# Early q and k, a reordered guess loop and early final sums in a two-step top-p attention graph layer

### What does this kernel compute?

```python
# x, adj: (4096, 128), (4096, 4096); D_ATTN = 64, STEPS = 2, TOP_P = 0.9
def top_p_attention(X, W1, W2, W3):
    q = X @ W1.T @ W2.T
    k = X @ W3.T
    probs = softmax(q @ k.T, axis=-1)
    # keep, in each row, the largest probabilities until 0.9 of the mass is reached
    A = probs * mask
    return A / maximum(A.sum(-1, keepdims=True), 1e-12)

X = maximum(layernorm(x), 0.0)
R = adj + eye(N); R = R / R.sum(-1, keepdims=True)
Z, Xf, Xa = zeros_like(X), X, X
for n in range(STEPS):
    A = top_p_attention(Xa, W1, W2, W3)
    Xf = R @ Xf
    Xa = A @ Xa
    Z = Z + Xf @ U1[n].T + Xa @ U2[n].T
h = X + Z
out = x + (h - mean(h)) / sqrt(var(h) + LN_EPS) * ln_g + ln_b
```

### Which lines change?

In step 1, q and k of a group come from one product with the two weights side by side (wqk). Its first five groups are built in step 0, after tile 30 and ahead of the turning of tile 31, from a second copy of xa that is loaded earlier into a free buffer; the last two tiles are read from `fin`. GpSimd makes tile 1's first guess ahead of tile 0's second, and the first guess is split (`shape_of`). In step 1, the second count of tile t + 1 stands ahead of the exponential of tile t + 2, and the last guess ahead of the next first guess. At the end ScalarE sums and squares 28 tiles of z, ahead of the turning of tile 31, in place of VectorE.

```diff
@@ order of the loads (sync), step 0 and step 1
+                    if step == 1 and p == PAIRS - 2:
+                        sp.wait_ge(turn_full, fill_of_turn(1, NT - BUFS) + NB)
+                        sp.wait_ge(stored, stored_before(1, PAIRS - 3))
+                        sp.dma_start(z_early[:, 0:EARLY - 2, :], z_dram[:, 0:EARLY - 2, :]).then_inc(z_early_loaded, 16)
...
+                    if step == 0 and p == PAIRS - 1:
+                        sp.wait_ge(turn_full, fill_of_turn(0, NT - BUFS) + NB)
+                        sp.wait_ge(stored, stored_before(0, PAIRS - 2))
+                        sp.dma_start(xa_again[:, 0:(MOST - 2) * D],
+                                     xa_dram[:, 0:MOST - 2, :].rearrange("p t d -> p (t d)")).then_inc(again_most, 16)
@@ tensor
+                    if step == 1 and g == 0:
+                        pe.wait_ge(again_most, 16)
+                        pe.wait_ge(turn_free, fill_of_turn(0, NT - 1))
...
+                    if step == 1 and g == BEFORE_LAST:
                         pe.wait_ge(turn_free, FILLS)
                     if step == 1 and g == NB - 1:
-                        pe.wait_ge(xa_last_loaded, 16)
+                        pe.wait_ge(again_pair, 16)
+                        pe.wait_ge(fin_ready, 4 * PAIRS)
@@
+                if n >= NB:
+                    pe.matmul(ps_logits[:, n % 2, 0:BANK], wqk[:].rearrange("p a b -> p (a b)"), x_turned(n), start=True,
+                              stop=True).then_inc(qk_ready, 1)
+                    return
@@
                 for f in range(NB):
                     att_of_fill(step, NT - 2, f)
+                if step == 0:
+                    build_qk(1, range(BEFORE_LAST))
+                    pe.wait_ge(xt_copied, NB + BEFORE_LAST)
                 turn(step, NT - 1, lambda f: att_of_fill(step, NT - 1, f))
@@ scalar
+                    if step == 1 and g < BEFORE_LAST:
+                        keys, part = keys_of(g)
+                        act.activation(q_sb[DA:2 * DA, cols], ps_logits[0:DA, i, 0:BANK], ACT.Copy).then_inc(q_twice, 1)
+                        act.activation(keys, ps_logits[DA:2 * DA, i, 0:BANK], ACT.Copy, accum_out=part).then_inc(k_copied, 1)
@@
+            def sums_of(tiles):
...
+                for tile in tiles:
+                    act.activation(unused[:, bass.ts(tile, D)], z_early[:, tile, :], ACT.Copy,
+                                   accum_out=stat[:, 0, tile:tile + 1]).then_inc(z_summed, 1)
+            def squares_of(tiles):
+                act.wait_ge(z_mean_ready, 1)
+                for tile in tiles:
+                    act.activation(unused[:, bass.ts(tile, D)], z_early[:, tile, :], ACT.Square, bias=stat[:, 1, tile:tile + 1],
+                                   accum_out=stat[:, 5, tile:tile + 1]).then_inc(z_squared, 1)
@@
+                    if step == 1 and t + 1 < NT:
+                        count_again(step, t + 1)
                     if t + 2 < NT:
                         exp_of(step, t + 2)
                     if step == 0:
                         sum_rows(t)
-                    if step == 1 and t + 1 < NT:
-                        count_again(step, t + 1)
                     if step == 1 and t + 2 < NT:
                         evaluate(step, t + 2)
+                    if step == 1 and t == NT - 2:
+                        sums_of(range(EARLY - 2))
...
+                if step == 0:
+                    build_qk(1, range(BEFORE_LAST))
+                if step == 1:
+                    sums_of(range(EARLY - 2, EARLY))
+                    squares_of(range(EARLY))
+                    root(0)
                 take_turned(step, NT - 1)
@@ gpsimd
-                first_guess(step, 0)
+                for t in range(2):
+                    shape_of(step, t)
+                    first_guess(step, t)
                 next_guess(step, 0)
                 if step == 1:
                     last_guess(step, 0)
-                first_guess(step, 1)
-                if step == 1:
                     next_guess(step, 1)
@@
                     if t + 2 < NT:
-                        first_guess(step, t + 2)
+                        shape_of(step, t + 2)
                     if step == 1 and t + 1 < NT:
                         last_guess(step, t + 1)
+                    if t + 2 < NT:
+                        first_guess(step, t + 2)
                     if step == 1 and t + 2 < NT:
                         next_guess(step, t + 2)
                 add_z(step, PAIRS - 2)
+                if step == 1:
+                    early = slice(0, EARLY)
+                    pool.wait_ge(z_summed, EARLY)
+                    pool.tensor_scalar(stat[:, 1, early], stat[:, 0, early], -1.0 / D, None, mul).then_inc(z_mean_ready, 1)
+                    pool.wait_ge(z_squared, EARLY)
+                    pool.tensor_scalar(stat[:, 2, early], stat[:, 5, early], 1.0 / D, LN_EPS, mul, add).then_inc(final_var, 1)
@@ vector
                 if half == 0:
-                    dve.wait_ge(z_early_loaded, 16)
+                    dve.wait_ge(z_squared, EARLY)
...
+                    link(dve.tensor_tensor(z, z, over_rows(stat[:, 1, tiles]), ALU.add))
                 else:
                     dve.wait_ge(z_ready, STEPS * PAIRS)
-                link(dve.tensor_reduce(stat[:, 0, tiles], z, AX.X, ALU.add))
...
+                    link(dve.tensor_reduce(stat[:, 0, tiles], z, AX.X, ALU.add))
```

More of the change, by code:

```diff
@@ L88, in program @@
         q_top, xa_top = (ap.bitcast(BF16)[:, 1::2] for ap in (q_sb[:], xa[:].rearrange("p t d -> p (t d)")))
+        xa_again = bufs[:, 0, 0:NT * D]
+        again_top = bufs[:, 0, :].bitcast(BF16)[:, 1::2]
         warm = sb("warm", [P, 1])
@@ L94, in program @@
         z_base = fin[:, 0, :, D:2 * D]
+        fin_top = fin[:].rearrange("p b t d -> p (b t d)").bitcast(BF16)[:, 1::2]
         z_pair = sb("z_pair", [P, 2, D])
@@ L99, in program @@
         wk2 = sb("wk2", [D, 2, DA])
+        wqk = sb("wqk", [D, 2, DA])
         u_eye = sb("u_eye", [D, 2, 2 * D])
@@ L165, in program, with x_turned @@
         halves = (slice(0, DA), slice(DA, 2 * DA))
+        BEFORE_LAST = 5
+        gram_sum = ps_adj[:, 2 * P:2 * P + D]
+        def x_turned(n):
+            return x_t[n % 2] if n < NB else bufs[:, 1, bass.ts(n % 2, BANK)]
         def keys_of(g):
@@ L173, in program @@
         loaded_u = sem("loaded_u")
+        q_twice = sem("q_twice")
+        again_most = sem("again_most")
+        again_pair = sem("again_pair")
         centred = sem("centred")
@@ L239, in program @@
         x_out_loaded = sem("x_out_loaded")
+        z_pair_loaded = sem("z_pair_loaded")
+        z_summed = sem("z_summed")
+        z_mean_ready = sem("z_mean_ready")
+        z_squared = sem("z_squared")
         final_var = sem("final_var")
@@ L256, in fill_of_finish @@
             return fill_of_turn(step, min(2 * p + 2, NT - 1)) + NB
-        guess_order = ([(0, t, m) for t in range(NT) for m in range(GUESSES[0])] +
-                       [(1, 0, 0), (1, 0, 1), (1, 0, 2), (1, 1, 0), (1, 1, 1)] +
-                       [(1, t + late, m) for t in range(NT) for late, m in ((2, 0), (1, 2), (2, 1)) if t + late < NT])
+        guess_order = ([(0, 0, 0), (0, 1, 0), (0, 0, 1)] +
+                       [(0, t + late, m) for t in range(NT) for late, m in ((1, 1), (2, 0)) if t + late < NT] +
+                       [(1, 0, 0), (1, 1, 0), (1, 0, 1), (1, 0, 2), (1, 1, 1)] +
+                       [(1, t + late, m) for t in range(NT) for late, m in ((1, 2), (2, 0), (2, 1)) if t + late < NT])
         guess_count = {one: i + 1 for i, one in enumerate(guess_order)}
@@ L302, in load_base @@
                     sp.wait_ge(z_ready, PAIRS + p)
+                else:
+                    sp.wait_ge(xt_ready, STEPS * NB)
+                    sp.wait_ge(gram_ready, STEPS)
                 sp.dma_start(z_base, rows(z_dram, p)).then_inc(z_base_loaded, 16)
@@ L323, in _ @@
                         load_adj(step, p + 2, range(AB))
+                    if step == 1 and p == PAIRS - 2:
+                        sp.wait_ge(turn_full, fill_of_turn(1, NT - BUFS) + NB)
+                        sp.wait_ge(stored, stored_before(1, PAIRS - 3))
+                        sp.dma_start(z_early[:, 0:EARLY - 2, :], z_dram[:, 0:EARLY - 2, :]).then_inc(z_early_loaded, 16)
+                    if step == 1 and p == PAIRS - 1:
+                        sp.wait_ge(stored, stored_before(1, PAIRS - 2))
+                        sp.dma_start(z_early[:, EARLY - 2:EARLY, :], z_dram[:, EARLY - 2:EARLY, :]).then_inc(z_pair_loaded, 16)
+                    if step == 0 and p == PAIRS - 1:
[3 more added lines that the diff above has]
+                                     xa_dram[:, 0:MOST - 2, :].rearrange("p t d -> p (t d)")).then_inc(again_most, 16)
                     if p > 0 and (step == 0 or p < PAIRS - 1):
@@ L333, in _ @@
                     sp.wait_ge(stored, stored_before(0, PAIRS - 1))
```

(115 more changed lines are left out.)

### What does the profiler show before the change?

The page is one execution under the profiler, slowest core; times in us unless marked ns, Lnnn a source line. Parts: engine busy times, 40 slices in busy tenths (PEclk is TensorE's granted clock), DMA queues, the critical chain, the costliest instruction groups (busy, mean ns, idle before and its releaser), DMA issues.

```text
span 1935.0 us, 25962 instructions
## 1 busy us (share of the span) xinstructions
PE 1606.3 (83%) x8028; PEld 1194.9 (62%) x8028; DVE 1687.0 (87%) x3998; ACT 1376.8 (71%) x1555; POOL 1212.0 (63%) x2426
## 2 busy tenths in 40 slices
PE   6789999899999899986839939776997799799973
PEld 3467777676767677775326727554765576576763
DVE  6799999899999999982638989999988988999888
ACT  4488888688888788881458728665886687687851
POOL 0466666466666466650268838765887688788861
PEclk9889999899999999997869969987998899899986
DMA  6255555454555455534022202221222222122212
GB/s 230 88 175 175 183 183 183 133 177 171 177 172 181 141 181 183 184 138 147 1 87 91 93 0 93 94 87 40 93 77 76 90 91 94 58 95 77 89 71 77
DMA packets 67240, 231.08 MB, mean 119 GB/s; under 512 B 6672, under 2 KB 28368, under 8 KB 62160
## 3 DMA queue, kind: packets, MB, share of 16 engines
q1 hardware_dynamic: 61824, 161.50, 25.6%
q10 hardware_dynamic: 5200, 67.29, 9.3%
HBM read 216.45 MB, written 12.32 MB: 118 GB/s over the span
## 4 chain that ended last, share of the span: by engine, by line
PE 28%; POOL 26%; DVE 25%; issue 11%; ACT 8%; ACTq 1%; DMA 1%; DVEq 1%; POOLq 0%
PE ps_adj L482 9%; PE ps_turn L458 6%; PE ps_att L469 5%; DVE small L1097 4%; PE ps_logits L434 4%; POOL g L873 4%; DVE bufs L1053 3%; DVE below L1091 3%; ACT probs_t L668 2%; DVE bufs L1254 2%; POOL g L916 2%; PE ps_logits L423 2%; ACT unused L646 1%; DVE window L1112 1%; DVE small L1111 1%
## 5 line engine op out<-in xcount | busy, mean ns | idle before, releaser
L458 PE MATMUL ps_turn<-eye_sb,bufs 128*128 128x128 f32 x2048 | 325.4, 306 | 263.2 <-DVE bufs L1254 196.0
L668 ACT ACTIVATE probs_t<-ps_turn 128x512 f32<-128x512 f32 x512 | 286.6, 597 | 302.5 <-PE ps_turn L458 291.5
L458 PEld LDWEIGHTS ps_turn<-eye_sb,bufs 128*128 128x128 f32 x2048 | 242.4, 153 | 348.5 <-DVE bufs L1254 206.9
L469 PE MATMUL ps_att<-probs_t,xa 128*128 128x256 f32 x1920 | 429.9, 382 | 1.4 <-ACT probs_t L668 1.4
L469 PEld LDWEIGHTS ps_att<-probs_t,xa 128*128 128x128 f32 x1920 | 360.0, 190 | 90.9 <-issue 42.4
L1091 DVE SCALAR_TENSOR_TENSOR below<-bufs,top_of 128x4096 f32<-128x4096 f32 x65 | 291.4, 4484 | 68.8 <-POOLq L920 59.9
L1097 DVE MAX8 small<-below 128x8 f32<-128x256 f32 x1040 | 345.7, 411 | 0.0
L1053 DVE TENSOR_SCALAR_CACHE_REDUCE bufs<-ps_logits 128x1024 f32<-128x1024 f32 x256 | 301.6, 1212 | 14.2 <-PE ps_logits L434 13.2
L1254 DVE SCALAR_TENSOR_TENSOR bufs<-bufs,tests 128x4096 f32<-128x4096 f32 x64 | 286.6, 4478 | 19.1 <-remote 14.0
L434 PE MATMUL ps_logits<-k_sb,q_sb 64*128 64x512 f32 x1024 | 264.1, 633 | 3.3 <-DVE bufs L1053 2.8
L634 ACT ACTIVATE bufs<-bufs,neg_max 128x2048 f32<-128x2048 f32 x128 | 254.6, 1993 | 4.8 <-DVE neg_max L1059 4.8
(11 more groups left out here) (239 smaller groups left out, 2080.4 us busy)
## 6 DMA issues: line engine op xcount, KB each, us to landing
adj_buf<-adj_t SPq DMA_DIRECT2D x256, 512.0 KB, 4.4
xf<-adj ACTq DMA_DIRECT2D x32, 2048.0 KB, 7.6
z_sum<-z_pair SPq DMA_DIRECT2D x30, 128.0 KB, 1.8
xa<-x SPq DMA_DIRECT2D x8, 256.0 KB, 5.4
probs_t<-x SPq DMA_DIRECT2D x1, 2048.0 KB, 11.4
x_shifted<-probs_t SPq DMA_DIRECT2D x1, 2048.0 KB, 6.9
xa_next<-fin SPq DMA_DIRECT2D x16, 128.0 KB, 2.0
xf_next<-fin SPq DMA_DIRECT2D x16, 128.0 KB, 2.1
```

The lines of the kernel that those rows point to most:

```text
L458: mm = pe.transpose(ps_turn[:, f % 2, j * P:(j + 1) * P], bufs[:, buf, blk * P:(blk + 1) * P], eye_sb[:])
L469: mm = pe.matmul(ps_att[:, 0:2 * P], xa[:, j, :], probs_t[:, j, :], start=(j == 0), stop=(j == NT - 1))
L668: act.activation(probs_t[:, 4 * f:4 * f + 4, par * P:(par + 1) * P], ps_turn[:, f % 2, :].rearrange("p (j i) -> p j i", i=P), ACT.Copy).th ...
```

### How fast was the old version?

| what | value |
|---|---|
| time, median of 3 runs | 1935.23 us (1933.74 to 1937.53) |
| profiled execution: its time, its span | 1936.8 us, 1935.0 us |
| granted TensorE clock, share of full | 0.927 |
| busy: PE, DVE, ACT, POOL | 83%, 87%, 71%, 63% |
| tiles of step 1, 985 to 1860 us: DVE, PE, POOL, ACT busy | 780.8, 697.2, 662.8, 633.3 us of 875 |
| one pass of DVE over a tile (L1091, L1254) | 4.5 us |
| one pass of ACT over a tile (L646, L651, L659), half an exponential (L634) | 3.7 us, 2.0 us |
| POOL, 128x1 elements: most operations; two in each tile of step 1 between 1388 and 1440 us | 0.2 to 0.6 us; 4.2 to 4.5 us |

### Faster or slower?

The kernel now needs 4.7% more time.

The changed kernel takes 2027.24 us (median of four runs, 2021.93 to 2031.75), the kernel before 1934.87 us: a ratio of 1.0474, with a 95% interval of 1.0442 to 1.0507. The change costs about 92 us. The profiled execution of the changed kernel spans 2020.1 us, so its trace is 85.1 us longer than that of before.

What follows compares the result with a forecast made beforehand. The prediction took step 1 and its two joints as the path that sets the end. Gains of 15, 10 and 11 us sum to 36 us; with 6 us lost in step 1 it predicted 1905 us, range 1874 to 1942.

Steps and rivals of the forecast that it cites:

- the last term: Loop of step 1: VectorE gets its threshold earlier, but GpSimd is nearly saturated and ScalarE idles before the guess; 6 us lost.
- way to slower: Step 1: first guess meets VectorE's 4.5 us pass in most tiles; 60 us lost, about 1960 us; slower by over 0.2%: 0.17.
- The middle case: Loop of step 1: earlier threshold for VectorE against nearly saturated GpSimd and idle ScalarE, taken as 6 us lost.
- The joint: Between steps 0 and 1: five groups move ahead of tile 31's turning, the xa reload leaves the chain; 15 us gained.
- Tile 1: Step 1, tile 1: its first guess moves into the time in which ScalarE evaluates tile 0; 10 us gained.
- The end: After the last mask: sums and squares go to ScalarE ahead of it, one 3.9 us addition stays; 11 us gained.

### Why was the prediction wrong?

The prediction was faster, 1905 us, the sum of three gains (15, 10 and 11 us) and a loss of 6 us in the loop of step 1. The change measured 2027.24 us. The step that failed is the last term: the tiles of step 1 took 110.4 us more in the traces, though tile 1's gain lies in them too, and against the same kernel with the old order of the loop the loss is 126 us, not 6.

**The main cause.** The new order of the loop in step 1 costs the time: with that order alone taken back the changed kernel took 1901.11 us instead of 2027.24, and put alone into the kernel before it raised the time from 1931.72 us, measured beside it, to 2100.99 us. Before, ScalarE took the exponential of tile t + 2, then the second count of tile t + 1 (3.7 us), and GpSimd made the first guess of t + 2 ahead of the last guess of t + 1. After, the count stands ahead of the exponential, and on GpSimd the last guess (4.3 us in one tile, 1291.36 to 1295.63) stands ahead of the first. So GpSimd's operations between the first guess and its density (the second signal that ScalarE needs) come under two passes of VectorE: 32 of them lasted over 1.5 us, each 4.3 to 4.7 us, against one in the kernel before, and each of ScalarE's 17 waits for the density ends right behind one. Those waits went from 1.9 to 106.9 us, the waits for the guess from 94.7 to 118.7. ScalarE's later work in the same tile, copying the finished pair and the turned tile out of PSUM, comes late by as much, TensorE's turning waits for it, the logits stand behind the turning, and VectorE, which sets the pace, waited 156.4 us for logits instead of 13.2.

**Which order.** GpSimd's order, last guess ahead of the first, is what makes the logits late: with ScalarE's order taken back and GpSimd's kept, the changed kernel took 2183.12 us, and VectorE waited 303.0 us for logits. With GpSimd's taken back and ScalarE's kept it took 1972.85 us, with 13.5 us of waits for logits and 129.8 us for the last guess. Given GpSimd's new order, ScalarE's new order is a help, as it lets the count that the last guess needs come sooner; neither is good against the old pair.

**Was it seen?** In part. The prediction's way to slower described the course of the lateness (the first guess meets VectorE's pass, ScalarE idles 3 us more in twenty tiles, the lateness goes round by turning and logits) and gave it 60 us and a small chance. It had the wrong operations: only two of those up to the guess met a pass, and 32 of those behind it, which the density waits for, did. The wait for the density stood in no term of the sum. It was 6.65 to 6.95 us in 15 tiles, twice the forecast idle time, because VectorE's threshold pass follows its masking pass at once and each holds one operation.

**The middle case.** The 6 us came from balancing VectorE's earlier threshold against ScalarE's idle time. VectorE's wait for the last guess did fall, from 59.9 to 25.2 us, but the 34.7 us were less than a quarter of the new wait for logits. The prediction also called GpSimd nearly saturated; its busy time in the tiles of step 1 is 680 us of 912 before and 680 of 1022 after, so its load did not grow, but the place of its operations changed. Shortening a wait on one engine says little while the order that shortens it delays an engine that serves two others.

**The joint.** 15 us were forecast for building five of the eight groups of q and k in step 0 and for the reload of xa that leaves the chain; the trace shows 22.2 us, and 19.4 us with the old loop order. The last of the eight groups is copied out at 912.60 instead of 934.92. The mechanism was right, the size low: the early groups were to hold up the turning of tile 31 by about 5 us, and TensorE began it at 888.90, 1.9 us after the mask.

**Tile 1.** 10 us were forecast for the first guess of tile 1, made earlier. With the old loop order VectorE's second threshold pass starts 27.6 us earlier than before, 17.1 us of which the first pass already had, so tile 1 gave 10.5 us. The tiles as a whole gave only 5.8 us: part was given back in later tiles.

**The end.** 11 us were forecast for sums and squares made ahead by ScalarE. With the old loop order it is 11.7 us. In the whole change it is 4.4 us, because there ScalarE's squares end 3.5 us past the last mask and it reaches tile 31 7.7 us late, behind a root that waits for GpSimd. With the old loop order all three gains together made the trace 34.6 us shorter, and the median 30.6 us, against the 36 us forecast.

**Left open.** No run keeps the new order and takes VectorE's passes away from GpSimd's operations, so how much of the loss is these long operations and how much the order by itself was not separated. The same holds for the effect of moving two scalings behind the guess, ahead of the density. TensorE's clock fell too: its granted clock in the tiles fell from 0.91 to 0.86 of full, and was 0.91 with the old order. In the tile that it began to turn at 1762.04 us, after it had stood idle for 7.29 us, the granted clock was 0.50, which is 1.2 GHz, for the first 4 us, and the turning took 6.89 us; at full clock, in the kernel before from 1412.35 us, it took 5.2 us. What this adds to the 110 us was not separated.

### What carries over to other kernels?

Before moving a piece of work forward on an in-order engine, ask what it pushes back, and what the later work then meets: here 4.3 us of a last guess, moved ahead, pushed a chain of small GpSimd operations under VectorE's passes, and the lateness came round through three engines. Follow the late engine's next duties, not only the operation that waits: PSUM banks that it empties hold up TensorE, and TensorE's next products hold up VectorE. In a change of several parts, cost each against the schedule that the others leave: the same final sums were worth 11.7 us in one order of the loop and 4.4 us in the other.

### What did the runs show of the hardware?

A GpSimd operation on 128x1 elements takes 0.2 to 0.6 us. When it starts inside a VectorE pass over a tile with two SBUF inputs, it lasts to the end of the pass: 4.62 us beside the 4.47 us masking pass. In the trace of the changed kernel this held for all 114 GpSimd operations that started inside such a pass, at least 0.7 us before its end. Not expected was that one operation can be held through two passes in a row, which is rare (two operations of step 1 lasted over 6 us). In the kernel after, timeline, 1907 to 1917 us:

```profile
1907.93 4.48 DVE L1363 SCALAR_TENSOR_TENSOR bufs<-bufs,tests 128x4096 f32<-128x4096 f32 x1
1909.05 7.81 POOL L971 TENSOR_SCALAR g<-raw,g,point 128x1 f32<-128x1 f32 x1 [1.79 <-ACT point L715]
...
1912.33 4.48 DVE L1200 SCALAR_TENSOR_TENSOR below<-bufs,top_of 128x4096 f32<-128x4096 f32 x1
...
1916.99 3.36 DVE L1206 MAX8 small<-below 128x8 f32<-128x256 f32 x10
1917.27 0.23 POOL L973 TENSOR_SCALAR g<-g 128x1 f32<-128x1 f32 x1
```

The operation ends when the second pass does. Here the second pass follows without a gap; in the tile at 1748 us small VectorE operations stand between the two, and there one GpSimd operation of 0.37 us (1752.60) came through. Beside the maxima (one input) the next ones take 0.23 us. The Trainium skill, "SBUF — State Buffer", section "Who interferes with whom", says that a VectorE instruction with two SBUF inputs contends with a GpSimd instruction that reads SBUF, and that one with at most one SBUF input outside the two-port modes does not. This trace agrees, with 7.81 against 0.23 us.
